# Softmax weights turned with a diagonal of the inverse sums in place of the identity

### What is the reference?

```python
scores = (jnp.einsum('bhld,bhlkd->bhlk', q_c, k_c) + jnp.einsum('bhld,blkd->bhlk', q_r, key_r)) * scale
attn = jax.nn.softmax(scores.astype(jnp.float32), axis=-1).astype(v.dtype)
out = jnp.einsum('bhlk,bhlkd->bhld', attn, v)
```

### What does the change do?

GpSimd no longer multiplies the exponentials. It multiplies the identity, taken once for each block of the pair, by the inverse sums, which gives two diagonal matrices of 128 x 128. TensorE multiplies the raw exponentials with these in float32, in place of transposing the divided ones. GpSimd also waits until the diagonal of two pairs before has been used.

```diff
+        diagonal = [sb(f"diagonal{i}", [128, 2, 128], F32) for i in range(2)]
...
             def divide(i, p):
 
                 u = PAIRS_B * i + p
-                w = SPAN if p in far_pairs(i) else HEAD_KEYS
                 pool.wait_ge(inverted, u + 1)
-                pool.tensor_tensor(P[u % 2][:, :, 0:w], P[u % 2][:, :, 0:w],
-                                   small[u % 2][:, 3, :].unsqueeze(2).broadcast_to([128, 2, w]),
+                if u >= 2:
+                    pool.wait_ge(a_filled, A_AT[("PT", *step_place(u - 2))] + 1)
+                pool.tensor_tensor(diagonal[u % 2][:, :, :], ident.unsqueeze(1).broadcast_to([128, 2, 128]),
+                                   small[u % 2][:, 3, :].unsqueeze(2).broadcast_to([128, 2, 128]),
                                    ALU.mult).then_inc(divided, 1)
...
                 for k in range(2):
-                    last = pe.transpose(o[0:w, 128 * k:128 * k + 128], P[u % 2][:, k, 0:w], ident)
+                    last = pe.matmul(o[0:w, 128 * k:128 * k + 128], P[u % 2][:, k, 0:w], diagonal[u % 2][:, k, :],
+                                     start=True, stop=True)
                 if far:
                     for k in range(2):
-                        last = pe.transpose(o[:, 256 + 128 * k:384 + 128 * k], P[u % 2][:, k, WIN:SPAN], ident)
+                        last = pe.matmul(o[:, 256 + 128 * k:384 + 128 * k], P[u % 2][:, k, WIN:SPAN],
+                                         diagonal[u % 2][:, k, :], start=True, stop=True)
                 last.then_inc(a_filled, 1)
```

### What did one profiled run look like?

One profiled execution on the slowest core, in us unless ns is written; L12 is line 12 of the kernel. 1 busy time (PEld: TensorE's weight loads), 2 busy tenths in 40 slices (PEclk: granted clock), 3 DMA queues, 4 the chain that ended last, 5 costly groups with the idle time before them and its releaser, 6 DMA issues. The chain is left out here.

```text
span 1149.7 us, 26606 instructions
## 1 busy us (share of the span) xinstructions
PE 1075.0 (94%) x8594; PEld 882.4 (77%) x8594; DVE 977.9 (85%) x1896; ACT 686.1 (60%) x1773; POOL 579.1 (50%) x953
## 2 busy tenths in 40 slices
PE   5899999999877989999999999999869999999998
PEld 4788888888654678787887878887757888888886
DVE  7799999999877897998989898753186999999997
ACT  5555555555555675746666766777755555555554
POOL 4233434333127777976667788788442233332321
PEclk9999999999977899999999999999969999999999
DMA  2567676777502101010111111210005777767773
GB/s 59 106 143 157 138 160 139 155 148 148 109 24 68 41 20 60 23 43 23 42 42 37 34 33 42 60 43 7 1 19 106 153 151 148 152 141 157 138 160 86
DMA packets 83161, 101.09 MB, mean 88 GB/s; under 512 B 57281, under 2 KB 70785, under 8 KB 75137
## 3 DMA queue, kind: packets, MB, share of 16 engines
q1 hardware_dynamic: 82016, 99.41, 39.6%
q10 hardware_dynamic: 1056, 0.52, 0.2%
HBM read 97.40 MB, written 2.51 MB: 87 GB/s over the span
## 5 line engine op out<-in xcount | busy, mean ns | idle before, releaser
L364 ACT ACTIVATE silu_f<-bank 128x512 f32<-128x512 f32 x264 | 158.0, 598 | 242.8 <-PE bank L537 242.6
L254 POOL CAST whi_f<-raw_f 128x256 fp32r<-128x256 f32 (+1 forms) x132 | 80.2, 608 | 360.8 <-issue 264.3
L535 PE MATMUL bank<-xhi_f,whi_f 128*128 128x512 f32 x528 | 209.9, 397 | 6.5 <-DVE act_f L455 5.2
L537 PE MATMUL bank<-xhi_f,wlo_f 128*128 128x512 f32 x528 | 209.5, 397 | 0.0
L536 PE MATMUL bank<-xlo_f,whi_f 128*128 128x512 f32 x528 | 208.3, 395 | 0.0
L470 DVE TENSOR_TENSOR act_f<-gated_f,mask_f 128x512 f32<-128x512 f32 x256 | 184.4, 720 | 17.6 <-DVE gated_f L458 5.9
L475 DVE TENSOR_TENSOR alo_f<-act_f,ahi_f 128x512 fp32r<-128x512 f32 x264 | 195.2, 739 | 0.4
L458 DVE TENSOR_TENSOR gated_f<-silu_f,bank 128x512 f32<-128x512 f32 x256 | 174.7, 682 | 16.2 <-PE bank L537 11.9
L373 ACT ACTIVATE ahi_f<-act_f 128x512 fp32r<-128x512 f32 x264 | 165.1, 625 | 12.9 <-DVE act_f L455 6.6
L1391 PE MATMUL bank<-ctab,hot 128*128 128x128 f16 x2048 | 127.8, 220 | 9.4 <-DVE G L1292 7.9
L916 POOL TENSOR_TENSOR tmp<-G,trig 128x128 f32<-128x128 f32 x240 | 132.2, 580 | 4.1 <-DVE G L1292 3.9
(11 more groups left out here) (189 smaller groups left out, 1961.0 us busy)
## 6 DMA issues: line engine op xcount, KB each, us to landing
mask_f<-mask_dram_f SPq DMA_DIRECT2D x124, 512.0 KB, 5.8
idxb<-idx_dram SPq DMA_DIRECT2D x30, 512.0 KB, 3.8
raw_f<-n_ffn_expert_gate_k_dram SPq DMA_DIRECT2D x64, 64.0 KB, 5.9
raw_f<-in_ffn_expert_up_k_dram SPq DMA_DIRECT2D x64, 64.0 KB, 5.7
raw_f<-n_ffn_expert_down_k_dram SPq DMA_DIRECT2D x64, 64.0 KB, 5.3
cwin<-cpad SPq DMA_DIRECT2D x80, 16.0 KB, 2.1
mask_dram_f<-weightT_f SPq DMA_DIRECT2D x4, 256.0 KB, 3.0
out_dram<-xs SPq DMA_DIRECT2D x4, 256.0 KB, 2.7
```

The source lines that it names most:

```text
L364: act_e.activation(silu[m % 2][:, :], gate_ps[m % 2][:, :], ACT.Silu).then_inc(silu_done, 1)
L535: pe.matmul(out, whi[slot][:, i, :], hi, start=first, stop=False)
L537: return pe.matmul(out, wlo[slot][:, i, :], hi, start=False, stop=last)
```

### What were the times without the change?

| | |
|---|---|
| the profiled execution | 1151.6 us, span 1149.7 us |
| TensorE busy / its weight loads | 1075.0 us (94%) / 882.4 us (77%) |
| VectorE busy | 977.9 us (85%) |
| ScalarE busy | 686.1 us (60%) |
| GpSimd busy | 579.1 us (50%) |
| mean granted clock of TensorE | 0.972 of full speed |
| softmax product on GpSimd (L945) | 62.6 us in 64 instructions |
| exponentials (L1007) | first at 369.6 us, last at 826.6 us |

### What was expected?

The prediction took TensorE and VectorE as both near full in attention, with a ring of TensorE, ScalarE and GpSimd late. Its terms, 5 + 9 - 5, made 9 us slower: 1161 us, range 1153 to 1173.

### Faster or slower?

Run time went up by 1.1%.

The kernel became slower: 1164.14 us median of four runs (1162.74 to 1165.64) against 1153.14 for the kernel before beside them, a ratio of 1.0106 with a 95% interval of 1.0091 to 1.0121, so 11 us by the medians and 12 by the ratio. The profiled execution took 1165.51 us, span 1163.7.

The account below looks back on a forecast made before the run.

Parts of the forecast that it names:

- 0.44 us of TensorE for a pair, 27 us in all: Attention, turning the weights: a far pair of blocks goes from four TensorE instructions to eight; 27 us if all showed.
- 5 us in the first eleven tiles, 0.44 us a tile: First eleven attention tiles: VectorE paces most steps; only the pair ahead of the index scores delays it, 5 us.
- 9 us in the last five tiles, 1.76 us a tile: Last five attention tiles: scores VectorE waits for come right behind the turned weights, so nearly all shows, 9 us.
- GpSimd's shorter product gives back about 5 us: Last five tiles and the first: GpSimd's product, 256 elements for 416, ends earlier and gives back about 5 us.
- The other side: the late tiles hang on GpSimd, and TensorE's work hides in its waits (1147 us): Late tiles: GpSimd's saving of up to 1.4 us a tile passes through, about 1147 us; faster was given 0.08.

### Why was the prediction right?

The kernel was forecast 9 us slower, at 1161 us (1153 to 1173), because TensorE has more to do. It came out 11 to 12 us slower, at 1164.14. The main cause is that a float32 product is two loads and two matmul instructions where a float32 transpose is one of each. With that alone, the weights turned by ordinary products with the identity and GpSimd's division as before, the kernel took 1168.87 us against 1152.80; with every transpose just issued twice it took 1166.63 against 1152.26.

**0.44 us of TensorE for a pair, 27 us in all.** Right. The trace after shows 0.89 us from the first load of the turning to the next group, where it was 0.44. Each load of the products is slower by itself (150 and 192 ns against 119 and 141), yet the pace stays at 0.11 us. The matmul rows, 273 ns at the median for the transposes and 273 and 276 for the products, say nothing of it. The Trainium skill, in "TensorE: Matmul & The Clock Gate", Part 4, tells of about 275 ns for a transpose within a kernel, most of it access latency; the trace agrees in the figure, and its pace of 110 ns shows that this is not what one costs in a row of them.

**5 us in the first eleven tiles, 0.44 us a tile.** The mis-sized term. The products alone cost 7.9 us in nine of these tiles, 0.88 us a tile, twice as much. The prediction held that VectorE sets the pace for most steps and that only one pair lies ahead of the index scores. In the ninth tile, which was followed through, TensorE works with hardly a pause from its own last wait for VectorE, at the gather of the tile's second step, to the index scores. Three pairs are turned in this stretch, and it grew from 21.31 to 22.69 us, with the products alone as with the whole change; VectorE waited 2.60 us at its end, and 4.25 us after the change. That wait was in the profile before: 26.0 us over the attention for the index scores. Other tiles were as the prediction had them, or cheaper: with the products alone the sixth, eighth and tenth grew by less than 0.2 us, as TensorE still had waits in them that took up the work, and the seventh, ninth and eleventh by 1.4 to 1.9. With products for pairs 1 and 2 only, the nine tiles grew by 5.1 us, with products for pairs 0 and 3 only by 2.5: neither half is free, and pairs 1 and 2, both turned ahead of the index scores, cost twice as much as the other two, of which one is turned behind them.

**9 us in the last five tiles, 1.76 us a tile.** Right where it can be read: the products alone cost 5.0 us in three of them, 1.66 us a tile, with either half of the pairs good for about half of it. The last two tiles can't be compared, as the kernel before ran the fifteenth at a mean granted clock of 0.92, and the one with the products alone at 1.00.

**GpSimd's shorter product gives back about 5 us.** Right in size, though the prediction had no sum for it: with the diagonals alone, and the transposes kept, the kernel took 1147.18 us against 1152.80. GpSimd's product took 0.27 us less for a pair, where up to 0.34 was forecast, and TensorE waited 14.5 us for the diagonals where it had waited 17.3 for the divided exponentials. The place was only half right. The prediction looked to the last tiles and to the first; three of the last tiles became 0.9 us shorter, but nine earlier ones 1.5 us, and there VectorE was busy for 3.9 us less. Its one-hot comparisons took 868 ns on average for 907, a gain that the prediction did not have. How the 5 us divide between the two can't be said from single traces, which differ by some microseconds from run to run.

**The other side: the late tiles hang on GpSimd, and TensorE's work hides in its waits (1147 us).** Refuted: the late tiles took nearly the whole of TensorE's cost. The 1147 us came about only with the transposes kept.

So the total is partly luck, as two misses offset each other. The products alone cost 10.1 us over the first eleven tiles, where 5 had been put down, and 5.5 over the last five, where it was 9. The second miss may be smaller: the kernel before took 22.66 us for its fifteenth tile at the lower clock, and with the diagonals alone that tile took 20.53 at full clock, so by this estimate up to 2.1 us more belong to the last five. Less 5 for GpSimd that makes 10.6 to 12.7 us, against 9 forecast and 11 to 12 measured.

### What carries over to other kernels?

Folding a scaling into a transpose is free only if the product costs what the transpose costs. In float32 it doubled the instructions, and on an engine whose loads were busy for 83 of 100 us, over half of that showed. Count such a change in instructions times the pace at which they follow one another, read from the starts of groups in the timeline, and not in the duration of one. An engine that is less busy than another, by the average, may still hold the path for a part of every turn of the loop: look for the wait that the busier engine has once a turn, and count as exposed all that the other does between its own last wait and that point. Do so turn by turn: where the other still has waits of its own there, added work goes into them first.

### What did the runs show of the hardware?

- A comparison on VectorE (128x2048, float16, L1225) went with the length of GpSimd's product: 903 to 907 ns on average in the five kernels where GpSimd multiplies the exponentials, 871 after the change and 868 with the diagonals alone. With the change GpSimd's busy time fell by 15.4 us and VectorE's by 4.8, VectorE's instructions being the same. The Trainium skill, in "GPSIMD Engine Reference", section 1, has the two engines share SBUF interfaces, with contention in some of VectorE's modes and with two SBUF inputs. The trace agrees in the direction; that this is the cause was not tried by itself.
- The granted clock made single traces differ by as much as parts of the change. After the change it was 0.68 from 410 to 420 us, though TensorE had been busy for 6.96 of the 10 us before; in the kernel before it was 1.00 there, after 6.88 of 10. This second tile took 33.04 us with the change, at a mean of 0.85, and 29.88 before, at 0.94. It took 32.56 with the diagonals alone and 32.92 with the transposes doubled, but 30.23 with the products alone. So it goes with neither half of the change, and it is why only tiles at the full clock were compared. Executions of one kernel differ as well: with the change 1165.51 and 1165.64 us at a mean clock of 0.969, 1162.74 and 1162.77 us at 0.974 and 0.973.

```profile
410.00:420.00 10.00, 10.00 (x89) 8.11 (x87) 7.87 (x15) 5.71 (x20) 8.62 (x14) 0.68 0.16 53
420.00:430.00 10.00, 10.00 (x91) 7.38 (x90) 6.43 (x11) 8.63 (x22) 3.82 (x7) 1.00 0.01 4
```

These are two stretches after the change. The columns are the busy time and instructions of TensorE's matmuls, its weight loads, VectorE, ScalarE and GpSimd, then the granted clock, the DMA share and GB/s: the clock, third from the end, is at full level (1.00, 2.4 GHz) in the second, and between its two levels of 1.2 and 2.4 GHz on average in the first.
